# Moving an accumulator merge to GpSimd, and two of seven pair sums in three rounded TensorE passes

## What was changed

The merge of the two accumulators is taken from VectorE and given to GpSimd. In steps 0 and 1 it stands ahead of the gathers of the next tile, later behind the first group of them; the fold and the making of `x2` on VectorE move from after chunks 2 and 3 to after chunks 4 and 5. From step 3 on, the pair chunks 2 and 5 are split: ScalarE copies the product rounded, VectorE subtracts to get the rest, and TensorE sums with three rounded passes in place of one float32 matmul. The weights of these two chunks are split once. To make room, `wt2` shares the memory of `x0_diag` and is loaded after the last `make_s`, and the context weights share that of `r2`.

```diff
@@
-AT_FOLD, AT_X2 = 2, 3
+AT_FOLD, AT_X2 = 4, 5
+SPLIT = [2, 5]
+AT_HIGH = [6, 15]
+AT_REST = [7, 16]
...
@@ sync
-                for dst, src in ((wt1_sb[:, :, :], wt1), (wt2_sb[:, :, :], wt2),
-                                 (wt3_sb[:, :], wt3), (bt1_sb[:, :], bt1), (bt2_sb[:, :], bt2),
+                for dst, src in ((wt1_sb[:, :, :], wt1), (wt3_sb[:, :], wt3), (bt1_sb[:, :], bt1), (bt2_sb[:, :], bt2),
...
+            sp.wait_ge(s_made, TILES)
+            sp.dma_start(wt2_sb, wt2).then_inc(wt2_loaded, 16)
...
@@ gpsimd
+            def merge(n, tp):
+
+                wait(gp, v_op, (n + 1) * V_OPS)
+                wait(gp, g_op, (n + 1) * G_OPS)
+                nc.gpsimd.tensor_tensor(acc_v[:, tp, :], acc_v[:, tp, :], acc_g[:, tp, :],
+                                        ALU.add).then_inc(folded, 1)
...
                 for t in range(tiles_of(s)):
+                    n, before = s * GROUPS + t, (par * GROUPS + t + 1) % 2
+                    begun = isinstance(s, int) and s < 2
+                    if begun and (t or s):
+                        merge(n - 1, before)
...
+                        if i == 0 and not begun:
+                            merge(n - 1, before)
                         if not is_first(s) or t > 0:
                             add(s, par, t, c)
...
             run_steps(gp, step, 2)
+            merge(TILES - 1, (TILES - 1) % 2)
...
@@ scalar
+            def round_pairs(s, k):
+                c, width = SPLIT[k], tiles_of(s) * P
+                act.wait_ge(pairs_ready, (s - 1) * PAIR_CHUNKS + c + 1)
+
+                before = SPLIT[k - 1] + 1 if k else SPLIT[-1] + 1 - PAIR_CHUNKS
+                act.wait_ge(pairs_used, (s - 1) * PAIR_CHUNKS + before)
+                nc.scalar.activation(pairs_hi[:, 0:width], pairs[:, c % PAIR_BUFS, 0:width],
+                                     ACT.Copy).then_inc(pairs_hi_ready, 1)
...
+                            if at in AT_HIGH and is_split(s + 1):
+                                round_pairs(s + 1, AT_HIGH.index(at))
...
@@ vector
+            def rest_of_pairs(s, k):
+                c, width = SPLIT[k], tiles_of(s) * P
+                dve.wait_ge(pairs_hi_ready, splits_to(s, k))
+                nc.vector.tensor_tensor(pairs_lo[:, 0:width], pairs[:, c % PAIR_BUFS, 0:width],
+                                        pairs_hi[:, 0:width],
+                                        ALU.subtract).then_inc(pairs_lo_ready, 1)
...
+                            if at in AT_REST and is_split(s + 1):
+                                rest_of_pairs(s + 1, AT_REST.index(at))
...
-                    merge(n, (par * GROUPS + t) % 2)
...
@@ tensor, sum_pairs
-                pe.wait_ge(pairs_ready, i + 1)
-                mm(out, w0[0:rows, w], pairs[0:rows, buf, 0:width], start=first,
-                   stop=final).then_inc(pairs_used, 1)
+                if c in SPLIT and is_split(s):
+                    k = SPLIT.index(c)
+                    pe.wait_ge(pairs_lo_ready, splits_to(s, k))
+                    hi, lo = pairs_hi[0:rows, 0:width], pairs_lo[0:rows, 0:width]
+                    mm(out, w0_hi[0:rows, k, :], hi, start=first, stop=False)
+                    mm(out, w0_lo[0:rows, k, :], hi, start=False, stop=False)
+                    mm(out, w0_hi[0:rows, k, :], lo, start=False, stop=final).then_inc(pairs_used, 1)
+                else:
+                    pe.wait_ge(pairs_ready, i + 1)
+                    if isinstance(s, int) and s == 2:
+                        pe.wait_ge(w0_lo_ready, 1)
+                    mm(out, w0[0:rows, w], pairs[0:rows, buf, 0:width], start=first,
+                       stop=final).then_inc(pairs_used, 1)
...
+            pe.wait_ge(wt2_loaded, 16)
             for k in range(HIDDEN1 // P):
                 pe.wait_ge(h1_ready[k % 2], k // 2 + 1)
```

More of the change, by code:

```diff
@@ L59 @@
 W2_FIELDS = 3
-MLP_LOADS = 12
+MLP_LOADS = 11
 W2_WHOLE = 6
@@ L166, in program @@
         pairs = sb("pairs", [GF, PAIR_BUFS, GROUPS * P], f32)
+        w0_hi = sb("w0_hi", [GF, len(SPLIT), CROSS], f32r)
+        w0_lo = sb("w0_lo", [GF, len(SPLIT), CROSS], f32r)
+        pairs_hi = sb("pairs_hi", [GF, GROUPS * P], f32r)
+        pairs_lo = sb("pairs_lo", [GF, GROUPS * P], f32r)
         w1_hi = sb("w1_hi", [P, FIELDS * CROSS], f32r)
@@ L179, in program @@
         wt1_sb = sb("wt1_sb", [P, 3, HIDDEN1], f32)
-        wt1_context_raw = sb("wt1_context_raw", [3 * CONTEXT, HIDDEN1], f32)
         wt1_context_parts = sb("wt1_context_parts", [3 * CONTEXT, HIDDEN1], f32r)
-        wt2_sb = sb("wt2_sb", [P, HIDDEN1 // P, HIDDEN2], f32)
         wt3_sb = sb("wt3_sb", [P, HIDDEN2 // P], f32)
@@ L192, in program @@
         x0_diag = sb("x0_diag", [P, 2, GROUPS, SPT * FCOLS], f32)
+        wt2_sb = x0_diag[:, :, :, :].rearrange("p i t w -> p (i t w)")[
+            :, 0:HIDDEN1 // P * HIDDEN2].rearrange("p (k m) -> p k m", m=HIDDEN2)
         x1_hi = sb("x1_hi", [P, 2, GROUPS * P], f32r)
@@ L200, in program @@
         r2 = sb("r2", [P, BATCH], f32)
+        wt1_context_raw = r2[0:3 * CONTEXT, :]
         with ExitStack() as until_rounded:
@@ L247, in program @@
         mlp_loaded = sem("mlp_loaded")
+        wt2_loaded = sem("wt2_loaded")
         w2_loaded = [sem(f"w2_loaded{i}") for i in range(len(W2_LOADS) - 1)]
@@ L266, in program @@
         w0_ready = sem("w0_ready")
+        w0_hi_ready, w0_lo_ready = sem("w0_hi_ready"), sem("w0_lo_ready")
+        pairs_hi_ready, pairs_lo_ready = sem("pairs_hi_ready"), sem("pairs_lo_ready")
         w1_hi_ready = sem("w1_hi_ready")
@@ L312, in pair_rows, with splits_to, is_split @@
             return GF
+        def splits_to(s, k):
+            return (s - 3) * len(SPLIT) + k + 1
+        def is_split(s):
+            return not isinstance(s, int) or s > 2
         def wait(engine, semaphore, value):
@@ L635, in _ @@
                 round_w1(i)
+            nc.scalar.activation(
+                w0_hi[:, :, :], w0[:, :].rearrange("p (c h) -> p c h", h=CROSS)[:, 2:6:3, :],
+                ACT.Copy).then_inc(w0_hi_ready, 1)
             run_steps(act, step)
@@ L692, in multiply_pairs, with rest_of_w0 @@
                                         shifted, ALU.mult).then_inc(pairs_ready, 1)
+            def rest_of_pairs(s, k):
[4 more added lines that the diff above has]
+                                        ALU.subtract).then_inc(pairs_lo_ready, 1)
+            def rest_of_w0():
+                dve.wait_ge(w0_hi_ready, 1)
+                nc.vector.tensor_tensor(
+                    w0_lo[:, :, :], w0[:, :].rearrange("p (c h) -> p c h", h=CROSS)[:, 2:6:3, :],
+                    w0_hi[:, :, :], ALU.subtract).then_inc(w0_lo_ready, 1)
             def expand_tile(t):
@@ L781, in add_product @@
                                         prod[:, SLOT[c], 0:width], ALU.add).then_inc(g_op, 1)
[L783 to L788, removed]
             def fold(n, tp):
@@ L834, in step @@
                             make_x2(n - 1, before)
+                        if is_first(s) and at == AT_R0:
+                            rest_of_w0()
                         if has(s, 1):
+                            if at in AT_REST and is_split(s + 1):
+                                rest_of_pairs(s + 1, AT_REST.index(at))
                             if at in multiplies_at(s):
```

## The computation

```python
e = jnp.stack([tbl_0[ids[:, 0]], ..., tbl_38[ids[:, 38]]], axis=1)   # (512, 39, 16)
x0 = xk = e
for W in (f0, f1, f2):                       # (39*39, 128), (128*39, 128), (128*39, 128)
    z = einsum('bfd,bgd->bfgd', x0, xk).reshape(b, f * g, d)
    cur = einsum('bpd,pm->bmd', z, W)
    outs.append(cur)
    xk = cur
z = sum(concatenate(outs, axis=1), axis=-1)  # (512, 384)
h = maximum(concatenate([z, dense_ctx], axis=1) @ W_top1 + b_top1, 0)
h = maximum(h @ W_top2 + b_top2, 0)
y = h @ W_top3
```

## Baseline

| | |
|---|---|
| median of 3 runs | 654.61 us (652.97 to 656.0) |
| the profiled execution's own time | 655.29 us |
| its span | 653.4 us |
| granted TensorE clock, mean | 0.997 |
| busy: TensorE / VectorE / ScalarE / GpSimd | 98% / 85% / 83% / 58% |
| share of the chain that ended last: TensorE / DMA / VectorE / ScalarE | 91% / 3% / 2% / 2% |
| GpSimd add of 128x512 (`acc_g`), mean of 126 | 1361 ns |
| GpSimd gather, mean of 168 | 1070 ns |
| VectorE product of 117x384 (`pairs`), mean of 147 | 613 ns |
| load of `wt2`, issued with eleven other loads near 53 us | 512 KB |

### One profiled run, no edit

How to read it: one execution, slowest core, us unless ns; L and a number is a source line. 1 busy time by engine, 2 the same in 40 slices (tenths; PEclk the granted TensorE clock), 3 DMA queues, 4 the chain that set the end, 5 groups by cost and what they waited for, 6 DMA issues and landing times.

```text
span 653.4 us, 13286 instructions
## 1 busy us (share of the span) xinstructions
PE 637.5 (98%) x2664; PEld 486.3 (74%) x2664; DVE 555.8 (85%) x1407; ACT 541.4 (83%) x1899; POOL 380.0 (58%) x340
## 2 busy tenths in 40 slices
PE   6988999999999999999999999999999999999998
PEld 6766677777777777777777777777777777786673
DVE  2876899989889889898899988989889889898982
ACT  2767588998989989889898898998989989898851
POOL 6755586666655666656568565666655656333530
PEclk9999899999999999999999999999999999999999
DMA  6045223021130221302303123032130320201100
GB/s 227 12 106 167 47 97 101 12 93 49 54 98 11 91 73 32 96 12 90 99 7 96 31 72 99 12 91 59 44 98 11 91 82 23 94 5 64 69 0 0
DMA packets 29833, 42.76 MB, mean 65 GB/s; under 512 B 16791, under 2 KB 25500, under 8 KB 27345
## 3 DMA queue, kind: packets, MB, share of 16 engines
q1 hardware_dynamic: 24019, 41.18, 19.8%
q0 software_dynamic: 5664, 1.36, 2.3%
q10 hardware_dynamic: 130, 0.00, 0.0%
HBM read 39.24 MB, written 1.91 MB: 63 GB/s over the span
## 4 chain that ended last, share of the span: by engine, by line
PE 91%; DMA 3%; DVE 2%; ACT 2%; issue 1%; POOL 0%; SPq 0%; DVEq 0%; ACTq 0%; POOLq 0%
PE y_ps L927 21%; PE y_ps L928 21%; PE y_ps L929 21%; PE x_ps L913 14%; PE s_ps L939 5%; DMA x_shifted<-x_scratch 2%; PE y_ps L1064 1%; PE y_ps L1066 1%; PE y_ps L1065 1%; PE y_ps L1082 1%; ACT prod L587 1%; DMA S<-in_table,rows_sb 1%; PE y_ps L1071 1%; PE x_ps L1012 1%; DVE s_lo L875 1%
## 5 line engine op out<-in xcount | busy, mean ns | idle before, releaser
L587 ACT ACTIVATE prod<-y_ps,x_rows 128x128 f32<-128x128 f32 x1216 | 338.4, 391 | 48.9 <-PE y_ps L929 41.4
L927 PE MATMUL y_ps<-w_hi,x_hi 128*128 128x512 f32 (+1 forms) x640 | 309.1, 483 | 1.4 <-ACT x_hi L560 0.7
L479 POOL TENSOR_TENSOR acc_g<-acc_g,prod 128x512 f32<-128x512 f32 x126 | 171.5, 1361 | 173.8 <-ACT prod L587 172.5
L928 PE MATMUL y_ps<-w_lo,x_hi 128*128 128x512 f32 (+1 forms) x640 | 249.9, 391 | 0.0
L929 PE MATMUL y_ps<-w_hi,x_lo 128*128 128x512 f32 (+1 forms) x640 | 249.6, 390 | 0.0
L765 DVE SCALAR_TENSOR_TENSOR acc_v<-y_ps,x_rows,acc_v 128x128 f32<-128x128 f32 x768 | 215.0, 341 | 4.5 <-PE y_ps L929 2.1
L469 POOL DMA_INDIRECT gathered<-in_table,rows_now x168 | 179.8, 1070 | 55.1 <-issue 39.4
L772 DVE TENSOR_TENSOR acc_v<-acc_v,prod 128x512 f32<-128x512 f32 (+1 forms) x192 | 135.3, 705 | 55.1 <-ACT prod L587 54.6
L927 PEld LDWEIGHTS y_ps<-w_hi,x_hi 128*128 128x128 f32 x640 | 120.7, 189 | 44.5 <-DVE acc_v L765 0.9
L928 PEld LDWEIGHTS y_ps<-w_lo,x_hi 128*128 128x128 f32 x640 | 120.9, 189 | 40.1 <-issue 0.3
L929 PEld LDWEIGHTS y_ps<-w_hi,x_lo 128*128 128x128 f32 x640 | 120.4, 188 | 25.6
(11 more groups left out here) (95 smaller groups left out, 298.0 us busy)
## 6 DMA issues: line engine op xcount, KB each, us to landing
x_shifted<-x_scratch SPq DMA_DIRECT2D x20, 1228.5 KB
x_rep<-x_scratch SPq DMA_DIRECT2D x21, 175.5 KB
x_diag<-x_rows SPq DMA_DIRECT2D x176, 7.5 KB
gathered<-in_table,rows_now POOLq DMA_INDIRECT x168
S<-in_w SPq DMA_DIRECT2D x6, 416.0 KB, 6.6
w_raw<-in_w SPq DMA_DIRECT2D x1, 1344.0 KB, 7.3
x_scratch<-gathered SPq DMA_DIRECT2D x21, 58.5 KB
wt_sb<-in_wt SPq DMA_DIRECT2D x1, 768.0 KB
```

The source lines that it names most:

```text
L479: nc.gpsimd.tensor_tensor(acc_g[:, tp, 0:width], acc_g[:, tp, 0:width], prod[:, SLOT[c], 0:width], ALU.add).then_inc(g_op, 1)
L587: last = nc.scalar.activation(into[:, i * CROSS:(i + 1) * CROSS], y_bank(c)[:, i * CROSS:(i + 1) * CROSS], ACT.Copy, scale=x0_rows[:, par, ...
L927: mm(y, hi, w1_hi[:, w], start=True, stop=False)
L928: mm(y, hi, w1_lo[:, w], start=False, stop=False)
```

## Measured

Change in run time: +10.9%.

The changed kernel takes 724.55 us (median of 4 runs, 722.41 to 730.89) against 654.88 us of the kernel before in the same comparison: a ratio of 1.109, 95% interval 1.105 to 1.112. It is slower by 70 us.

What follows compares the result with a forecast made beforehand. The prediction took the sum of TensorE's passes to bound the kernel: 654.6 less 4.3 for split chunks, less 0.5 at the start, plus 0.6 in the tail, gives 650.4 us, range 646.5 to 656.0.

Steps and rivals of the forecast that it cites:

- Only what shortens TensorE's passes counts: Middle of the run: TensorE never waits, busy all 30.00 us of a window, so its passes set the end.
- the other engines' work is off the path: Per step: VectorE loses three merges, gains two subtractions; ScalarE gains two copies; GpSimd gains three merges; no time counted.
- Each merge still ends before VectorE reaches the later fold.: Each tile: by estimate GpSimd, at some 24 us of a 26.6 us step, finishes its merge before VectorE's fold.
- The strongest way to the other side: GpSimd delivers a merge late, VectorE and TensorE wait, 0.2 us a tile, about 663 us; chance of slower 0.13.
- Three rounded passes for one float32 matmul save 0.12 us: Split chunks, steps 3 to 20: 36 chunks save 0.12 us each, 4.3 us, almost all on the path.
- Start and tail: Start: step 2's transfer, -0.5 us; tail: last merge takes 1.3 us on GpSimd, not 0.70, +0.6 us.

## Looking back

### Why the prediction was wrong

It said 650.4 us, 4 us faster; the kernel takes 724.6 us, 70 us slower.

- **"Only what shortens TensorE's passes counts", and the other engines' work is off the path.** This is the step that failed. It took VectorE's slack from busy shares (near 27 of 30 us) and added and took away durations as if each engine ran alone. **The main cause of the 70 us is that GpSimd's adds and VectorE's operations on two operands in SBUF exclude one another, so that a merge moved to GpSimd is paid again on VectorE.** With the merge left on VectorE, fold and `x2` after chunks 2 and 3 as before and nothing split, an added GpSimd add of the merge's shape (128x512) that nobody reads took the kernel from 654.3 to 704.4 us and VectorE's busy time from 555.8 to 646.5 us. With a fill of memory, which reads nothing, and an add of 128x8 there instead, though together they kept GpSimd longer (113.4 us against 85.1), it took 672.9 us. (Both kernels keep the later load of `wt2`.) In the changed kernel VectorE should have been busy for 533 us (555.8, less 44.0 of merges, plus 21 of the new subtractions) and was for 612.8: 80 us more, for 83.8 us of merges on GpSimd.
- **How the delay reaches TensorE.** The stretched operations make `x2` or stand right ahead of it. In the changed kernel an add of 0.68 us took 1.47, a fold of 0.41 took 1.51, an `x2` of 0.28 took 1.41, and TensorE waited 2.57 us. All such waits come to 48.9 us.
- **"Each merge still ends before VectorE reaches the later fold."** Right: the folds waited 1.4 us in all. It was the wrong thing to look at.
- **The later place of fold and `x2`.** The prediction gave it no term. With this alone changed, the kernel before took 677.9 us against 653.3: `x2`, which had been ready 1.7 us ahead of TensorE at the median, was ready 0.05 to 0.45 ahead. There too VectorE met GpSimd: `x2` ran into a GpSimd add in nearly every tile, and the three longest waits (8.0 us together) follow an `x2` of 1.4 to 2.0 us in place of 0.28. With the merge on GpSimd as well, and without the split, it took 775.7 us. Put one chunk earlier in the changed kernel it gave 731.2 us, since VectorE stayed stretched.
- **The strongest way to the other side.** The prediction's rival had TensorE waiting for VectorE because GpSimd delivers late, 0.2 us a tile, 663 us. The wait for VectorE came true, at 0.95 us a tile (2.85 us a step), but by stretching and not by lateness.
- **The clock.** No term stood for it. After a wait of 2.57 us in the changed kernel 512-column passes started 0.43 us apart and not 0.23, and the granted clock from 302 to 305 us was 0.52. The mean clock of 0.981, where it was 0.997, makes at most 11.7 of the 70 us; in the changed kernel without the split, with a wait of 3.8 us in each step, it was 0.938.
- **Three rounded passes for one float32 matmul save 0.12 us.** Right in size. In the changed kernel they start at 316.42, 316.60 and 316.77 and the next chunk at 316.94, 0.52 us. With the split alone undisturbed steps took 26.46 us and not 26.69, twice 0.12 less. But with the split alone the kernel took 662.0 us against 653.3, as its subtraction pushed a product into a GpSimd add in 7 of 17 steps, and TensorE waited 1.0 us each time.
- **Start and tail.** The prediction took 0.5 us off for the transfer of step 2. It was issued 0.6 us later (54.98 us against 54.36), yet TensorE reached the fourth `make_s` at 74.70 us and not 77.90. In the kernel before, VectorE's first product behind the transfer began at 64.32 us and took 2.24 us; in the changed one it began at 63.89 and took 0.54. A wait of 4.07 us for `x2` ahead of 97.11, behind a VectorE add of 3.51 us in place of 0.68 that met the merge, took the gain back. In the tail the last merge takes 1.26 us and not 0.70, and the last two `make_s` are 5.02 us apart and not 4.31: +0.7, against +0.6 forecast.

The prices of the passes and of the last merge were right, and the work that was put off the path, at zero, held the result.

### What to carry to other kernels

Work moved from VectorE to GpSimd is not free for VectorE: count the time in which both have operands in SBUF as VectorE's time, and look where it falls. 85 us of GpSimd adds cost VectorE 91. Before an engine's result is made later, measure how long ahead of its consumer it is ready now, and what the other engine does at the new place; here an order two chunks later, alone, cost 25 us. When TensorE is the bound, every wait that it newly gets can cost twice, once as the wait and once in the passes behind it at the lower clock.

### What the runs showed of the hardware

- A VectorE operation on two SBUF operands that begins during a GpSimd add doesn't run at half speed: it ends a fixed time after the add does. In the changed kernel from 100 to 580 us, 31 adds of 512 columns ended 0.55 to 0.56 us after it, 22 products of 384 columns 0.41 to 0.43, and 16 folds of 256 columns 0.28 to 0.29. Alone they take 0.68, 0.55 and 0.41 us, so most of each runs after the GpSimd add has ended. The adds took 1.38 us in the mean then, the folds 1.50.
- Operations with an operand in PSUM keep their time: 221 multiply-adds that began during a GpSimd add took 0.34 us each, like the others, and the subtraction of `x_hi` from PSUM (128x384) took 0.54 to 0.55 us in all cases, 7 of them begun during a GpSimd add.
- It can also hit an operation that begins ahead of the GpSimd add, while a gather still runs on GpSimd. In the kernel with the split alone a product began at 162.36, 0.54 us ahead of the add's recorded start at 162.90, and took 2.26 us, to the end of the add and beyond. It doesn't always: in the changed kernel from 100 to 580 us 32 products of 384 columns began during a gather less than 0.65 us ahead of an add, and 8 of them were stretched, up to 2.33 us, while 24 kept 0.55. In the changed kernel without the split one took 2.34 us, begun 0.62 us ahead. The section "Who interferes with whom" of "SBUF — State Buffer" in the Trainium skill states: "Issue order, not op shape, decides who blocks." By the recorded starts the product came first here and still was the one delayed, so the starts in the trace don't tell who holds the interface.
- It works the other way too: GpSimd's add of 128x8 took 0.20 us at the least and 2.02 to 2.04 us in 14 of 64 cases. In each of the 14 it ran beside five VectorE operations on two SBUF operands in a row and ended 0.06 us after the last of them. In the changed kernel the 8 folds that began at most 0.010 us behind a GpSimd add kept their 0.41 us, and the add took 1.56 to 1.58 us instead of 1.30; the `x2` at 299.28 us, begun 0.016 us behind one, was the one delayed.
- A wait of TensorE wasn't always followed by the lower clock. After one of 1.12 us ahead of 311.80 in the changed kernel the passes stayed 0.23 us apart (granted clock 1.00 to 314 us); after the one of 3.77 us in the changed kernel without the split they were 0.43 apart for 6 us (granted clock 0.50).
